# A graph-and-experts kernel: the first norm in three groups, the mean taken after the second weights, the last scaling on another engine

## The edit

- First norm: the statistics, the square root and the reciprocal are taken for three groups of tiles (8, 8 and 9), the second and third between the rows of the first attention layer.
- The zero fill of the second accumulator stands behind eight indirect gathers on GpSimd instead of ahead of them.
- Third block: the table in DRAM holds the normed rows times the second weights. So each tile is turned and multiplied before the table is written, and after the edge loop the sums are divided by the counts and added to x at once. Statistics, square root and router rows then go in four groups.
- The pair buffers hold all 25 tiles, and so do the `y` rows of the last stage. All pair loads are issued without waits, the `y` loads eight tiles ahead of them.
- Last stage: the scaling of `y` moves from VectorE (subtract, multiply) to ScalarE (scale and bias), with the bias from a small VectorE operation per group.
- The token gathers of the first expert stage wait for the last turned row of the shared expert, instead of for its last result.

```diff
-        g.memset(spare_flat, 0.0).then_inc(pool_set, 1)
...
+        g.memset(spare_flat, 0.0).then_inc(pool_set, 1)
...
-    LN_FIRST = 1
+    THIRD = ceil_div(NT - 1, 3)
+    THIRDS = [range(0, THIRD), range(THIRD, 2 * THIRD), range(2 * THIRD, NT)]
+    LN_FIRST = len(THIRDS)
     LN_PICKS = LN_FIRST + NNG
     LN_GRAPH = LN_PICKS + NGR
-    LN_LAST = LN_GRAPH + 1
-
-    def ln_stats(v, use, tile_ready):
-        for j in range(NT):
-            tile_ready(j)
+    LN_LAST = LN_GRAPH + NNG
+
+    def third_stats(v, n):
+        for j in THIRDS[n]:
+            x_part(v, j)
             vo(v.bn_stats(stats[:, j, :], x[:, j, :]))
         vo.wait()
-        for j in range(NT):
+        for j in THIRDS[n]:
             vo(v.bn_aggr(mean_var[:, j, :], stats[:, j, :]))
         vo.wait()
-        v.tensor_scalar(rstd, mean_var[:, :, 1], EPS, None, ALU.add).then_inc(var_ready, 1)
-        v.wait_ge(root_ready, use + 1)
-        vo(v.reciprocal(rstd, rstd))
-        vo.wait()
-
-    def ln_root(a, use):
-        a.wait_ge(var_ready, use + 1)
-        a.activation(rstd, rstd, ACT.Sqrt).then_inc(root_ready, 1)
+        part = slice(THIRDS[n][0], THIRDS[n][-1] + 1)
+        v.tensor_scalar(rstd[:, part], mean_var[:, part, 1], EPS, None, ALU.add).then_inc(var_ready, 1)
+
+    def third_reciprocal(v, n):
+        part = slice(THIRDS[n][0], THIRDS[n][-1] + 1)
+        v.wait_ge(root_ready, n + 1)
+        vo(v.reciprocal(rstd[:, part], rstd[:, part]))
+        vo.wait()
+
+    def third_root(a, n):
+        part = slice(THIRDS[n][0], THIRDS[n][-1] + 1)
+        a.wait_ge(var_ready, n + 1)
+        a.activation(rstd[:, part], rstd[:, part], ACT.Sqrt).then_inc(root_ready, 1)
...
+            if layer == 0 and j in (3, THIRD + 2):
+                third_root(a, 1 + j // THIRD)
...
+                        if i in (0, THIRD, 2 * THIRD):
+                            third_reciprocal(v, i // THIRD)
                         if i >= 4:
                             v.wait_ge(feat_turned, 2 * (i - 3))
                         ln_row(v, rows_in[:, i % 4, :], i).then_inc(ln_row_ready, 1)
+                        if i in (2, THIRD + 1):
+                            third_stats(v, 1 + i // THIRD)
...
-            g.wait_ge(x_shared, NT)
+            g.wait_ge(shared_turned, 2 * NT)
...
-            ln_root(a, LN_GRAPH)
-            tokens_scalar(a, 1, range(NT))
+            for n, nodes in enumerate(NODES):
+                part = rstd[:, nodes[0]:nodes[-1] + 1]
+                a.wait_ge(var_ready, LN_GRAPH + n + 1)
+                a.activation(part, part, ACT.Sqrt).then_inc(root_ready, 1)
+                tokens_scalar(a, 1, nodes)
...
-        done = 0
-        for j in range(NT + 1):
-            if j < NT:
+        for n in range(NGR + 2):
+            rows = table_scalar(a, GROUPS[n - 2]) if layer == 0 and n >= 2 else iter(())
+            for j in GROUPS[n] if n < NGR else ():
                 wait_picked(a, layer, j)
-                rows = m.picked[:, j % PICKS, :, :]
+                pair = m.picked[:, j, :, :]
                 for k in range(2):
-                    o = a.activation(rows[:, k, :], rows[:, k, :], ACT.Copy, scale=m.pair_w[:, k, j:j + 1])
+                    o = a.activation(pair[:, k, :], pair[:, k, :], ACT.Copy, scale=m.pair_w[:, k, j:j + 1])
                 o.then_inc(pair_scaled, 1)
-            while done < NGR and (j > GROUPS[done][-1] or j == NT):
-                part = rstd[:, GROUPS[done][0]:GROUPS[done][-1] + 1]
-                a.wait_ge(var_ready, first + done + 1)
+                next(rows, None)
+            if 1 <= n <= NGR:
+                part = rstd[:, GROUPS[n - 1][0]:GROUPS[n - 1][-1] + 1]
+                a.wait_ge(var_ready, first + n)
                 a.activation(part, part, ACT.Sqrt).then_inc(root_ready, 1)
-                done += 1
+            for _ in rows:
+                pass
+            if layer == 1 and n >= 2:
+                last_scalar(a, n - 2)
+
+    def last_scalar(a, n):
+
+        a.wait_ge(shift_ready, shift_ready_from + n + 1)
+        for j in GROUPS[n]:
+            y = spaces[1].y[:, j, :]
+            a.activation(y, y, ACT.Identity, bias=shift[:, j:j + 1], scale=rstd[:, j:j + 1]).then_inc(scaled_in, 1)
...
-            ln_stats(v, LN_GRAPH, lambda j: v.wait_ge(x_graph, x_graph_value[j]))
-            v.wait_ge(x_graph, 3 * NT)
-            for i in range(NT):
-                if i >= 4:
-                    v.wait_ge(token_turned, 2 * (NT + i - 3))
-                    v.wait_ge(token_landed[i % 4], 16 * slot_count(1, i - 4, 4))
-                ln_row(v, m.tok[:, i % 4, :], i).then_inc(token_row, 1)
+            rows = iter(())
+            for n in range(NNG):
+                mean_nodes_vector(v, n, rows)
+                rows = token_rows_vector(v, 1, n)
...
+        for j in range(NT):
+            pairs_sync(q, 0, j)
         for n, name in ((0, "L1_gnn_b1"), (1, "L1_gnn_b2")):
-            q.dma_start(b12[:, n, :], dr[name].partition_broadcast(P)).then_inc(mean_w_landed, 16)
-        for i in range(NT + 2 * PICKS):
-            if i < NT:
-                pairs_sync(q, 0, i)
-            if i >= 2 * PICKS:
-                j = i - 2 * PICKS
-                n = rows_of(j)
-                q.wait_ge(norm_row, j + 1)
-                q.dma_start(norm_table[j * P:j * P + n, :], n_rows[0:n, j % NR, :]).then_inc(norm_landed[j % 4], 16)
+            q.dma_start(b12[:, n, :], dr[name].partition_broadcast(P)).then_inc(mean_b_landed, 16)
+        for j in range(NT):
+            n = rows_of(j)
+            q.wait_ge(table_kept, j + 1)
+            q.dma_start(norm_table[j * P:j * P + n, :], t_rows[0:n, j % 4, :]).then_inc(norm_landed[j % 4], 16)
...
+    def mean_turned_scalar(a, j):
+        a.wait_ge(turned_psum, 2 * (j + 1))
+        if j >= 2:
+            a.wait_ge(own_psum, j - 1)
+        a.activation(n_T[:, j % 2, :], bank[j % 2][:, 0:K * P], ACT.Copy).then_inc(turned_T, 1)
+
+    def table_scalar(a, nodes):
+
+        for j in range(nodes[0], nodes[-1] + 2):
+            if j <= nodes[-1]:
+                mean_turned_scalar(a, j)
+            if j > nodes[0]:
+                i = j - 1
+                a.wait_ge(own_psum, i + 1)
+                if i >= 4:
+                    wait_table_written(a, i - 4)
+                a.activation(t_rows[:, i % 4, :], bank[2 + i % 2][:, 0:D], ACT.Copy).then_inc(table_kept, 1)
+            yield
+
     def mean_scalar(a):
-        for j in range(2 * NT):
-            a.wait_ge(turned_psum, 2 * (j + 1))
-            if j >= 2:
-                a.wait_ge(own_psum, j - 1)
-            a.activation(n_T[:, j % 2, :], bank[j % 2][:, 0:K * P], ACT.Copy).then_inc(turned_T, 1)
+        for j in range(NT, 2 * NT):
+            mean_turned_scalar(a, j)
...
-        which = j // NT
+        which = 1 if j < NT else 0
         p.wait_ge(turned_T, j + 1)
-        if j >= 2:
-            p.wait_ge(x_graph, product_value(j - 2))
+        if 2 <= j < NT + 2:
+            p.wait_ge(table_kept, j - 1)
+        elif j >= NT + 2:
+            p.wait_ge(x_graph, 2 * (j - 2 - NT) + 1)
...
+        for j in range(NT + 1):
+            if j < NT:
+                p.wait_ge(norm_row, j + 1)
+                turn_mean_tensor(p, j, n_rows[:, j % 4, :])
+            if j:
+                product_tensor(p, j - 1)
...
-                    turn_mean_tensor(p, j, n_rows[:, j % 4, :])
+                    turn_mean_tensor(p, NT + j, n_rows[:, j % 4, :])
                 else:
-                    product_tensor(p, j)
+                    product_tensor(p, NT + j)
...
-        for i in range(NT + 2):
-            if 1 <= i <= NT:
-                p.wait_ge(mean_row, i)
-                turn_mean_tensor(p, NT + i - 1, means[:, (i - 1) % 4, :])
-            if i >= 2:
-                product_tensor(p, NT + i - 2)
...
+            if n == 1:
+                mean_weights_vector(v)
             if n:
                 group_root(v, 0, n - 1)
                 for j in GROUPS[n - 1]:
-                    if j >= NR:
-                        v.wait_ge(norm_landed[j % 4], 16 * slot_count(0, j - NR, 4))
-                    ln_row(v, n_rows[:, j % NR, :], j).then_inc(norm_row, 1)
+                    if j >= 4:
+                        v.wait_ge(turned_psum, 2 * (j - 3))
+                    ln_row(v, n_rows[:, j % 4, :], j).then_inc(norm_row, 1)
+        v.wait_ge(mean_b_landed, 16 + 32)
+        v.tensor_tensor(b12[:, 0, :], b12[:, 0, :], b12[:, 1, :], ALU.add).then_inc(b12_ready, 1)
...
-        for i in range(NT + 2):
-            if i < NT:
-                if i >= 4:
-                    v.wait_ge(turned_psum, 2 * (NT + i - 3))
-                v.tensor_scalar(means[:, i % 4, :], sums[:, i, 0:D], r_cnt[:, i:i + 1], None,
-                                ALU.mult).then_inc(mean_row, 1)
-            if i >= 2:
-                j = i - 2
-                v.wait_ge(own_psum, NT + j + 1)
-                v.wait_ge(x_graph, 2 * j + 2)
```

(140 more changed lines are left out.)

13 lines of the change are left out of this document (6 added, 7 removed).

## The computation

```python
x = x + gat(gat(layernorm(x)))                  # two attention layers over the edges, 8 heads
x = x + shared_expert(h) + top2_of_8_experts(h)         # h = layernorm(x), 1024 hidden units
# third block: h = layernorm(x)
agg = segment_sum(h[nbr], dst)
mean = agg / maximum(cnt, 1.0)[:, None]
x = x + h @ W1.T + b1 + mean @ W2.T + b2
# fourth block: h = layernorm(x), top 2 of 16 experts, 512 hidden units
y = h + sum(topk_w * expert_out)
x = x + (y - mean(y)) / sqrt(var(y) + EPS) * gamma + beta
```

## Where the time went without the edit

| | before |
|---|---|
| time, median of 3 runs | 2977.61 us (2972.95 to 2982.35) |
| the profiled execution's own time | 2975.39 us |
| its span | 2974.1 us |
| TensorE busy | 2128.1 us (72%) |
| VectorE busy | 1742.6 us (59%) |
| ScalarE busy | 1108.1 us (37%) |
| GpSimd busy | 2006.1 us (67%) |
| share of the chain that ended last: TensorE, GpSimd, VectorE, DMA | 34%, 10%, 5%, 4% |

### Profiler output for the unedited kernel

The page is one execution under the profiler, slowest core; times in us unless marked ns, Lnnn a source line. Parts: engine busy times, 40 slices in busy tenths (PEclk is TensorE's granted clock), DMA queues, the critical chain, the costliest instruction groups (busy, mean ns, idle before and its releaser), DMA issues.

```text
span 2974.1 us, 39670 instructions
## 1 busy us (share of the span) xinstructions
PE 2128.1 (72%) x10562; PEld 1702.2 (57%) x10562; DVE 1742.6 (59%) x4161; ACT 1108.1 (37%) x2947; POOL 2006.1 (67%) x1998
## 2 busy tenths in 40 slices
PE   4367768775777777778999999806555555749990
PEld 3245545554555555567889999804343333739980
DVE  7678988884777778883422222255554444564337
ACT  1486556653566666633233333220000000213333
POOL 2777767775777777777767777447777777027655
PEclk9588877777777777878999999958998877769995
DMA  5455455533555555324211111166333334312225
GB/s 135 123 134 131 127 127 134 135 96 96 131 135 135 133 135 136 90 61 142 85 56 39 38 37 39 55 209 201 103 103 103 103 103 97 101 54 72 71 64 171
DMA packets 211595, 315.02 MB, mean 106 GB/s; under 512 B 65825, under 2 KB 157044, under 8 KB 211092
## 3 DMA queue, kind: packets, MB, share of 16 engines
q0 software_dynamic: 84048, 198.89, 24.8%
q1 hardware_dynamic: 126342, 113.20, 12.8%
q10 hardware_dynamic: 990, 0.41, 0.1%
HBM read 276.44 MB, written 36.29 MB: 105 GB/s over the span
## 4 chain that ended last, share of the span: by engine, by line
PE 34%; POOL 10%; DVE 5%; issue 4%; DMA 4%; ACT 1%; SPq 0%; DVEq 0%; POOLq 0%
PE bank L1798 11%; PE bank L1915 10%; POOL arena L2194 10%; PE bank L1866 3%; PE bank L1879 3%; PE bank L2252 3%; DMA arena<-norm_table,arena 2%; PE bank L1826 1%; PE bank L1901 1%; PE bank L2219 1%; DMA arena<-pair_rows 1%; PE bank L1818 1%; DVE x_nodes L2425 0%; DVE ln_stats L2273 0%; DMA norm_table<-arena 0%
## 5 line engine op out<-in xcount | busy, mean ns | idle before, releaser
L685 POOL DMA_INDIRECT arena<-table,arena x830 | 806.4, 972 | 332.8 <-issue 233.4
L823 PE MATMUL bank<-arena 128*128 128x264 f32 x1660 | 609.1, 514 | 188.2 <-DVE arena L1062 122.2
L823 PEld LDWEIGHTS bank<-arena 128*128 128x128 f32 x1660 | 382.3, 249 | 299.9 <-DVE arena L1037 87.6
L1341 POOL DMA_INDIRECT sorted_places<-edge_value,edge_place x391 | 418.9, 1071 | 119.2 <-issue 119.2
L2194 POOL DMA_INDIRECT arena<-norm_table,arena x415 | 405.5, 977 | 138.1 <-issue 118.2
L2252 PE MATMUL bank<-arena 128*128 128x258 f32 x830 | 270.1, 481 | 184.9 <-DMA arena<-norm_table,arena 179.6
L1721 ACT ACTIVATE arena<-bank,arena 128x128 f32<-128x128 f32 x704 | 201.3, 369 | 380.1 <-PE bank L1798 380.1
L1798 PE MATMUL bank<-arena 128*128 128x128 f32 x2816 | 337.4, 276 | 0.2 <-DVE arena L2122 0.2
L2252 PEld LDWEIGHTS bank<-arena 128*128 128x128 f32 x830 | 186.6, 235 | 261.6 <-DMA arena<-norm_table,arena 221.2
L2347 DVE TENSOR_TENSOR arena<-arena,bank 128x258 f32 x415 | 175.9, 424 | 273.4 <-PE bank L2252 242.4
L1062 DVE TENSOR_TENSOR arena<-arena,bank 128x264 f32 x830 | 313.5, 423 | 31.6 <-PE bank L823 27.6
(11 more groups left out here) (320 smaller groups left out, 3114.2 us busy)
## 6 DMA issues: line engine op xcount, KB each, us to landing
arena<-local_rows SPq DMA_DIRECT2D x206, 128.0 KB
arena<-in_L_ffn_w SPq DMA_DIRECT2D x32, 512.0 KB, 10.2
arena<-table,arena POOLq DMA_INDIRECT x830
arena<-pair_rows SPq DMA_DIRECT2D x48, 256.0 KB, 4.4
arena<-in_L_ffn_W1p SPq DMA_DIRECT2D x8, 1024.0 KB, 12.1
arena<-in_L_ffn_W2p SPq DMA_DIRECT2D x8, 1024.0 KB, 12.4
arena<-norm_table,arena POOLq DMA_INDIRECT x415
table<-arena SPq DMA_DIRECT2D x48, 132.0 KB, 2.0
```

Of the source, the lines that this page charges most:

```text
L685: g_.indirect_dma_start(out=ring[:, c % (RING * G), :], out_offset=None, in_=tables[layer], in_offset=bass.IndirectOffsetOnAxis(ap=item_sr ...
L823: p.matmul(bank[SUM_BANKS[i % 4]][:, 0:ROW], sum_hot[:, (g % 3) * G + k, :], ring[:, i % (RING * G), :], start=True, stop=True).then_inc(s ...
L1341: g.indirect_dma_start(out=sorted_places, out_offset=bass.IndirectOffsetOnAxis(ap=edge_at[0:n, c:c + 1], axis=0), in_=edge_value[0:n, c:c ...
```

## A guess before measuring

The kernel was taken as a row of stages that hand over at a point, each priced alone: -24 + 10 - 9 - 5 - 5 = -33, so 2945 us, 2925 to 2966 in 8 of 10 cases.

## Timing with the edit

Change in run time: -0.98%.

| | before | after |
|---|---|---|
| time, median | 2979.98 us (4 runs, 2972.95 to 2987.24) | 2950.52 us (4 runs, 2949.56 to 2952.70) |
| ratio after to before | | 0.9902, 95% interval 0.9876 to 0.9928 |
| span of the profiled execution | 2974.1 us | 2949.2 us |
| TensorE, VectorE, ScalarE, GpSimd busy | 2128.1, 1742.6, 1108.1, 2006.1 us | 2152.3, 1722.7, 1124.8, 2014.7 us |

The kernel became faster by 29.5 us by the medians, and by 24.9 us between the two profiled executions. Each begins and ends at the start of a named instruction, so that the stages add up to the spans.

What follows compares the result with a forecast made beforehand.

Steps and rivals of the forecast that it cites:

- Behind the loop: From neighbour sums to last router product: products dropped, statistics and rows joined in four groups, last product near 2581, minus 24 us.
- the work with the drain: After the neighbour sums: about 35 us of VectorE work, then a drain at TensorE's router pace of 1.17 us a tile.
- The wait behind the weight loads: After the neighbour sums: VectorE waits some 3 us behind the second weights' loads.
- Ahead of the table: Before the neighbour table: the product now stands there, ScalarE gets two copies more a tile, table some 10 us later.
- The fear that TensorE would stay at its low level: While making the table: 2.2 us a tile, table 30 us late, about 2988 us in all; slower was given 0.03.
- Last stage: 2895 to 2974 us: VectorE's 14.3 us of scaling goes to ScalarE, not all comes back, minus 9 us.
- a deduction for GpSimd: In the last stage: GpSimd has 1.6 us a tile, so not all of the 14.3 us comes back.
- this coupling: In the last stage: the group order ties GpSimd, at 1.6 us a tile, to ScalarE.
- Token gathers of the first expert stage: They no longer wait for the last shared add; gather and landing leave the chain, minus 5 us.
- Start of the kernel: First rows some 8 us sooner than 32.1, but later statistics enter the loop and the fill may hold VectorE: minus 5.

## Review

### Why the prediction was right in its sum and wrong in some of its terms

The forecast was 2945 us, 2925 to 2966; the kernel took 2950.5 us. Direction and size hold. That the sum came so close is in part luck: in the stages the gain was 24.9 us instead of 33, since 13 us that were forecast for the last stage and the start did not come, and some 7 came unforecast behind the loop and ahead of the table. The main cause is the third block, where the product with the second weights went from behind the edge loop to ahead of the table, the norm behind the loop went into four groups, and the pair rows got a buffer for every tile: its two stages became 21.2 us shorter (29.0 less behind the loop, 7.8 more ahead of the table). With the table and the norm put back as they were, and the buffers kept, the kernel took 2967.1 us, and the stretch behind the loop 72.9 us instead of 43.4.

**Behind the loop: forecast minus 24 us, measured minus 29.0.** The mechanism was right: product, statistics and router rows were three phases in series (last edge sum to last router product 72.4 us), and now VectorE's adds, statistics and rows overlap TensorE's router work. With all 25 tiles in one group the stretch took 52.0 us, in four groups 43.4, so 8.6 us are the groups' and some 21 the product's. What was over-priced is the work with the drain, the router products that are left when VectorE is done. The forecast took all of VectorE's work, 35 us, and put some 9 us of router products behind it; but the last group's eight rows (0.41 us each) fall inside these, so 3 us were counted twice. VectorE's adds and statistics also came closer together than their single times add up to: from the first add to the first row of the last group it took 31.8 us, waits included, and from there to the last router product 10.5. The wait behind the weight loads was priced right, at some 3 us. The first token row write took 8.53 us to land, behind 4 MB of weight loads, but VectorE waited for it only 3.4 us, and with the loads issued behind the rows the stretch was 3.4 us shorter (2.6 to 3.4 against all traces of the old order). A landing time on the chain is not what its removal gives; the idle time of the engine that waits for it is.

**Ahead of the table: forecast plus 10 us, measured plus 7.8.** The figure came out close, but it is the sum of two larger ones that the forecast did not separate. With the table of normed rows alone, and the new buffers, the table was ready in 58.7 us; before the change in 68.3; after it in 76.1. So the product costs 17.4 us here, and the buffers, together with the bias loads and table writes that now stand behind all pair loads, give 9.6. ScalarE's idle time before the pair scalings fell from 31.3 to 14.5 us. The product was moved, not removed: it cost 20.9 us behind the loop and costs 17.4 ahead of it, a net gain of 3.5, which is little beside what single traces differ by (up to 1.9 us in the stage ahead of the table). Most of what the third block gained is the groups (8.6) and the buffers (9.6). The share of the buffers alone, without the new order of the queue, wasn't run.

The fear that TensorE would stay at its low level there was half right. These are the windows of the changed kernel while it makes the table (us, then busy time and instructions of TensorE's matmuls and weight loads, VectorE, ScalarE, GpSimd, granted clock, DMA share, GB/s):

```profile
1930.00:1945.00 15.00, 1.03 (x4) 0.71 (x4) 14.82 (x46) 9.67 (x24) 9.10 (x11) 0.50 1.01 318
1945.00:1957.00 12.00, 9.98 (x37) 7.18 (x36) 6.63 (x24) 6.74 (x22) 2.89 (x4) 0.78 0.30 72
1957.00:1967.00 10.00, 8.07 (x32) 6.16 (x32) 4.95 (x18) 6.73 (x21) 2.90 (x4) 0.75 0.19 67
1967.00:1992.00 25.00, 16.61 (x83) 12.63 (x81) 9.32 (x31) 12.54 (x39) 2.90 (x4) 0.95 0.23 80
```

The clock stood at 0.50, the 1.2 GHz level, while TensorE had almost nothing to do, and for the first 4 us of its work, until 1948 us. In windows of 2 us it was then at 1.00 from 1950 to 1954, and at 0.50 again from 1956 to 1962, behind a gap of 1.74 us in TensorE's work. From 1962 to 1985 it was at 2.4 GHz. Four matmuls of a tile took 2.08 us at the start and 0.87 at the end. So there was no 30 us penalty.

**Last stage: forecast minus 9 us, measured minus 1.0. This is the term that failed most.** The forecast took VectorE's 14.3 us of scaling as the price and left most of it standing after a deduction for GpSimd. The runs show a gain and a loss of one size. With the scaling back on VectorE and all else as changed, the stage took 77.5 us instead of 78.0: 3.9 us lost in the steady part, 4.4 gained at the start, the time up to GpSimd's first product with gamma. The loss at the start is ScalarE's order. Its instructions run in the order in which they stand, and the first group's scaling stood behind the third group's pairs, whose last load was issued some 21 us into the stage and landed 7.46 us later. With the scaling put ahead of those pairs the stage took 74.2 us. The steady part, with 3.9 us instead of 9, is short of the forecast because VectorE was not what set it alone: the chain now alternates between GpSimd's gamma products (4.13 and 4.96 us for six tiles), its next pair sums, VectorE's statistics and ScalarE's scaling. The forecast named this coupling but gave it too little.

**Token gathers of the first expert stage: forecast minus 5 us, measured minus 3.9.** The gather and its landing, 1.64 and 2.70 us on the chain before, are off it. The landing and the first expert product on the chain before:

```profile
1511.86 2.70 DMA arena<-token_rows,arena
...
1515.29 0.85 PE bank L1798 x4
```

The first expert product starts 3.0 us after the last shared one ends instead of 6.9, and all six other kernels with this change have the 3.0 too. The stage in the table has minus 4.1, since it begins at the last gather of the attention layers. The last shared product ends at 1508.21 us before and at 1508.22 after.

**Start of the kernel: forecast minus 5 us, measured nothing. This term failed too.** The forecast had the first normed rows some 8 us sooner; they come 4.7 sooner, at 27.4 us instead of 32.1. But the rest of VectorE's work was not shortened, only moved. VectorE timeline of the changed kernel (start, length, line, operation, and the idle time before it with its releaser):

```profile
19.75 0.40 DVE L440 TENSOR_SCALAR ln_rstd<-ln_mean_var 128x8 f32<-128x8 f32 x1
27.12 0.20 DVE L445 RECIPROCAL ln_rstd<-ln_rstd 128x8 f32<-128x8 f32 x1 [6.97 <-ACT ln_rstd L451]
27.36 2.95 DVE L454 TENSOR_SCALAR arena<-x_nodes,ln_mean_var,ln_rstd 128x256 f32<-128x256 f32 x3
...
49.37 3.03 DVE L434 BATCH_NORM_STATS2 ln_stats<-x_nodes 128x6 f32<-128x256 f32 x9
```

The first third's variances were there at 20.2 us, and then VectorE waited 7 us for the square root. ScalarE had a transfer of item tiles to wait for ahead of it, as its timeline shows: its square root table load began at 25.59 us. The third group's statistics then stand in the middle of the loop, 3.0 us in which TensorE gets no row. The first gather of the first attention layer starts at 80.3 us, against 77.6 before. With the zero fill back in front it starts at 81.1 us, so the fill is not the reason. The 3.0 us in the middle of the loop would explain it, but no run had them elsewhere. By the last gather of the second layer the two traces are 0.2 us apart. Kernels that share this code word for word reached it up to 7.7 us apart, at 1239.7 to 1247.4 us against 1239.5 in the one trace of the kernel before. So a change of 3 us at the start can't be followed through to the end, and no trace shows a gain.

### What to carry to other kernels

Work that is moved from behind a loop to ahead of it is priced at both places; what shortens the whole is the overlap (the norm in four groups instead of one, 8.6 us) and the removed waits for buffers (9.6 us with the new order of the queue), while the move of the product itself brought 3.5 of the 20.9 us that it freed. When an operation moves to a less busy engine, look at what stands ahead of it in that engine's order: one scaling behind a load gave back all that the move had gained. And price a wait by the idle time of the engine that waits, not by the length of the transfer.

### What the runs showed of the hardware

A long fill on GpSimd held casts and tensor-scalar operations on VectorE that started during it, until it ended. GpSimd and VectorE in the timelines of the changed kernel:

```profile
1920.63 5.49 POOL L1676 MEMSET arena<- 128x6450 f32 x1
1926.04 0.14 POOL L1677 MEMSET arena<- 128x32 f32 x1
```

```profile
1921.01 5.41 DVE L2342 TENSOR_SCALAR arena<-arena 128x415 f32<-128x415 f32 x1 [1.62 <-DMA arena<-sorted_places]
1926.45 0.38 DVE L2344 CAST arena<-arena 128x415 int32<-128x415 f32 x1
```

The operation on 415 elements took 5.41 us and ended some 0.3 us behind the 5.49 us fill; the cast of the same width behind it took 0.38. The same happened at the start of the kernel: a cast took 5.59 us under the 5.6 us fill, and 0.23 us once the fill had been moved. Behind the gathers, the fill then met three normed rows, 2.95 us instead of the 1.06 of the run with the fill in front. A reciprocal at 27.12 us, in the middle of the same fill (23.91 to 29.52 us), took 0.20 us, as long as the next one outside it, so not every operation is held. The Trainium skill's page "SBUF — State Buffer", section "Who interferes with whom", has the rule: VectorE's second pair of ports is shared with GpSimd, casts and tensor-scalar operations can take it when their operands allow it, and whoever issues first holds it for the whole instruction while the other is blocked. The traces agree with it, 5.41 us against 0.38 for operations of the same width. A fill of this size is best put where VectorE has nothing of that kind to do.
